# Routing arithmetic of a fused attention and expert kernel: an early scan of the one-hot, a tile table on 80 partitions, and first rows scaled ahead of the base stores

**Profile.** One profiled execution on the slowest core, in us unless ns is written; L12 is line 12 of the kernel. 1 busy time (PEld: TensorE's weight loads), 2 busy tenths in 40 slices (PEclk: granted clock), 3 DMA queues, 4 the chain that ended last, 5 costly groups with the idle time before them and its releaser, 6 DMA issues.

```text
span 398.8 us, 9339 instructions
## 1 busy us (share of the span) xinstructions
PE 355.8 (89%) x3064; PEld 227.8 (57%) x3064; DVE 195.4 (49%) x570; ACT 172.9 (43%) x472; POOL 159.4 (40%) x268
## 2 busy tenths in 40 slices
PE   3977999999999999999999987969998989999780
PEld 2555666777777777776768866423443444344330
DVE  2479899867849769677525871111121112121110
ACT  2268969665665747656543011222323232332310
POOL 6256656422623434223111021343556464656421
PEclk9989999999999999999999998999999999999987
DMA  7420102010199000000018977294567696314950
GB/s 241 157 64 3 44 3 68 29 42 2 42 355 357 27 26 0 26 27 28 3 52 303 357 267 284 66 344 150 137 180 286 228 331 245 96 48 155 370 201 20
DMA packets 23326, 56.47 MB, mean 142 GB/s; under 512 B 7275, under 2 KB 14461, under 8 KB 19968
## 3 DMA queue, kind: packets, MB, share of 16 engines
q1 hardware_dynamic: 16704, 48.59, 34.2%
q0 software_dynamic: 2880, 6.31, 5.1%
q10 hardware_dynamic: 3712, 1.22, 1.2%
HBM read 149.94 MB, written 6.82 MB: 393 GB/s over the span
## 4 chain that ended last, share of the span: by engine, by line
PE 32%; issue 28%; DVE 16%; POOL 16%; ACT 5%; DMA 1%; POOLq 1%; DVEq 0%; ACTq 0%
PE ps L647 8%; POOL xs L500 5%; POOL attT L508 5%; PE ps L653 5%; PE ps L574 4%; PE ps L589 3%; POOL pool_carrier L489 3%; POOL out L515 3%; PE ps L628 2%; DVE arena L1116 2%; PE ps L599 2%; ACT arena L922 2%; DVE den L1125 2%; PE ps L774 2%; PE ps L614 1%
## 5 line engine op out<-in xcount | busy, mean ns | idle before, releaser
L447 POOL TENSOR_TENSOR arena<-arena,rden 128x308 f32<-128x308 f32 x64 | 44.7, 700 | 94.9 <-DVE rden L1129 94.2
L922 ACT ACTIVATE arena<-arena,negtop 128x77 f32<-128x77 f32 x256 | 70.6, 350 | 20.7 <-DVE negtop L1121 20.7
L1342 DVE TENSOR_TENSOR act_g<-act_g,ps 128x512 f32<-128x512 f32 x20 | 13.8, 688 | 92.2 <-PE ps L849 92.2
L489 POOL TENSOR_TENSOR pool_carrier<-neghalf 1x1 f32<-1x1 f32 x60 | 11.0, 183 | 87.7 <-DVE qT L1349 49.6
L849 PE MATMUL ps<-own,qT 128*32 128x512 f32 x320 | 38.1, 618 | 5.6 <-DMA own<-w_experts 4.7
L599 PE MATMUL ps<-ident,arena 128*77 128x128 f32 x256 | 40.5, 285 | 2.0 <-ACT arena L930 2.0
L849 PE MATMUL ps<-arena,qT 128*32 128x512 f32 x320 | 38.1, 619 | 3.7 <-DMA arena<-w_experts 3.5
L647 PE MATMUL ps<-xn2T,w_gu 128*128 (+1 forms) x160 | 39.5, 390 | 0.6 <-ACT xn2T L935 0.6
L599 PEld LDWEIGHTS ps<-ident,arena 128*77 128x77 f32 x256 | 30.1, 151 | 10.5 <-issue 6.6
L647 PEld LDWEIGHTS ps<-xn2T,w_gu 128*128 128x128 f32 x160 | 28.8, 190 | 10.0 <-issue 5.8
L1025 ACT ACTIVATE qT<-ps 128x256 f32<-128x256 f32 x20 | 7.7, 383 | 59.7 <-PE ps L838 59.7
(11 more groups left out here) (145 smaller groups left out, 588.0 us busy)
## 6 DMA issues: line engine op xcount, KB each, us to landing
own<-w_experts SPq DMA_DIRECT2D x44, 1024.0 KB
arena<-w_experts SPq DMA_DIRECT2D x44, 1024.0 KB
own<-w_experts SPq DMA_DIRECT2D x44, 512.0 KB
arena<-w_experts SPq DMA_DIRECT2D x44, 512.0 KB
arena<-x SPq DMA_DIRECT2D x8, 256.0 KB, 2.9
rows<-xn_now SPq DMA_DIRECT2D x7, 256.0 KB, 2.7
base<-x SPq DMA_DIRECT2D x5, 256.0 KB, 2.1
arena<-w_qkvoT SPq DMA_DIRECT2D x4, 256.0 KB, 5.1
```

Of the source, the lines that this page charges most:

```text
L447: pool.tensor_tensor(prob[k][:, :, :], prob[k][:, :, :], rden[k][:, :].rearrange("p (h o) -> p h o", o=1).to_broadcast([P, HU, K]), ALU.mu ...
L922: ins = act.activation(prob[k][:, h, :], prob[k][:, h, :], ACT.Exp, bias=negtop[k][:, h:h + 1])
```

**Old kernel.**

| | us |
|---|---|
| median of 3 runs (394.04, 400.36, 402.77) | 400.36 |
| profiled execution, device time | 400.48 |
| its span, first to last instruction | 398.8 |
| busy: TensorE, VectorE, ScalarE, GpSimd | 355.8, 195.4, 172.9, 159.4 |

**Task.**

```python
logits = x @ w_router.T
_, top_idx = jax.lax.top_k(logits, 1)
mask = jax.nn.one_hot(top_idx, E).sum(axis=1)
scores = jax.nn.sigmoid(logits) * mask
masked_inputs = scores.T[:, :, None] * x[None, :, :]
gate_up = jnp.einsum('eth,ehf->etf', masked_inputs, gate_up_proj)
gate, up = jnp.split(gate_up, 2, axis=-1)
expert_out = jnp.einsum('etf,efh->eth', up * jax.nn.silu(gate), down_proj)
shared = jax.nn.silu(x @ w_gate.T) * (x @ w_up.T) @ w_down.T
out = shared + expert_out.sum(axis=0)
```

**Change tried.** The one-hot is laid out expert by expert ([128, 16 experts, 16 token tiles]). VectorE scans it at once (`upto`, semaphore `upto_ready`). The counts become a sum of two products in one accumulation: `not_before` (-1 where `before` had 0) times the one-hot, plus `ones` times the scanned one-hot. A small product of `ones` with the last column of each expert's scan gives running totals (`seen_e`), from which slots and `upto_e` follow. The comparison with tile starts puts the 80 tiles on 80 partitions (`le_p`, `tile_p`), and a product with the identity (`find_tiles`) turns the result into a row on one partition. `find_tiles` stands in gate_up(1, 0), `find_tokens` in gate_up(1, 1) instead of gate_up(2, 0). The slot offsets are added (`moved`, `mine`) ahead of the tile code. hidden_out(1, 0) and (1, 1) follow at_tile and token. On ScalarE the base stores of batches 5 and 6 come after scale_rows(0) and read_xsT(0). GpSimd makes three more constants at the start. The diff, with declarations, semaphores and constant counts left out:

```diff
             pool.memset(neghalf[:, :], -0.5).then_inc(const_ready, 1)
-            pool.wait_ge(const_base, 2)
+            pool.memset(not_before[:, :], 0.0).then_inc(const_base, 1)
+            pool.wait_ge(const_base, 3)
...
-            pool.affine_select(out=before[:, :], in_=ones[:, :], compare_op=ALU.is_gt, fill=0.0,
+            pool.affine_select(out=not_before[:, :], in_=not_before[:, :], compare_op=ALU.is_gt, fill=-1.0,
                                base=0, pattern=[[1, P]], channel_multiplier=-1).then_inc(const_ready, 1)
...
+            pool.iota(tile_end[:, :], pattern=[[0, 1]], base=0, channel_multiplier=TS,
+                      allow_small_or_imprecise_dtypes=True).then_inc(const_ready, 1)
+            pool.memset(seen_e[:, 0:1], 0.0).then_inc(const_ready, 1)
...
             pe.wait_ge(onehot_ready, 1)
-            oh = onehot[:, :, :].rearrange("p t e -> p (t e)")
-
-            pe.matmul(ps[:, bank_cnt, 0:NTT * E], before[:, :], oh, start=True, stop=True)
-            pe.matmul(ps[:, bank_cnt, NTT * E:2 * NTT * E], ones[:, :], oh, start=True, stop=True).then_inc(cnt_psum, 1)
+            counts = ps[:, bank_cnt, 0:NTT * E]
+            seen_at, tiles_at = NTT * E, NTT * E + E
+
+            pe.matmul(counts, not_before[:, :], onehot[:, :, :].rearrange("p e t -> p (e t)"), start=True, stop=False)
+            pe.wait_ge(upto_ready, 1)
+            pe.matmul(ps[:, bank_tok, seen_at:seen_at + E], ones[:, :], upto[:, :, NTT - 1], start=True, stop=True).then_inc(seen_psum, 1)
+            pe.matmul(counts, ones[:, :], upto[:, :, :].rearrange("p e t -> p (e t)"), start=False, stop=True).then_inc(cnt_psum, 1)
+
+            def find_tiles():
+
+                pe.wait_ge(tile_p_ready, 1)
+                pe.matmul(ps[0:1, bank_tok, tiles_at:tiles_at + NT], tile_p[:, :], ident[0:NT, 0:NT], start=True, stop=True).then_inc(tile_psum, 1)
+
...
-            gate_up(1, 0, False)
+            gate_up(1, 0, False, find_tiles)
             down(0, 0, True)
-            gate_up(1, 1, False)
-            gate_up(2, 0, False, find_tokens)
+            gate_up(1, 1, False, find_tokens)
+            gate_up(2, 0, False)
             down(1, 1, True)
             gate_up(2, 1, False)
...
-            for g in range(NE, B - 1):
-                store_base(g)
-
...
             scale_rows(0, 0, 0)
             read_xsT(0)
-            store_base(B - 1)
+            for g in range(NE, B):
+                store_base(g)
...
-            dve.tensor_tensor(onehot[:, :, :], over_t(rank_rev[:, :]), over_e(top_w[:, :]), ALU.is_equal).then_inc(onehot_ready, 1)
+            dve.tensor_tensor(onehot[:, :, :].rearrange("p e t -> p t e"), over_t(rank_rev[:, :]), over_e(top_w[:, :]),
+                              ALU.is_equal).then_inc(onehot_ready, 1)
+            dve.wait_ge(onehot_ready, 1)
+            flat = lambda a: a[:, :, :].rearrange("p e t -> p (e t)")
+            dve.tensor_tensor_scan(flat(upto), ones[:, 0:1].to_broadcast([P, E * NTT]), flat(onehot), 0.0, ALU.mult, ALU.add).then_inc(upto_ready, 1)
...
-            dve.wait_ge(cnt_psum, 1)
...
-            step(dve.tensor_copy(tot[:, :, :], all_))
-            step(dve.tensor_tensor_scan(flat(upto), ones[:, 0:1].to_broadcast([P, E * NTT]), flat(tot), 0.0, ALU.mult, ALU.add))
-            step(dve.tensor_tensor(prev[:, :, :], upto[:, :, :], tot[:, :, :], ALU.subtract))
-            step(dve.tensor_reduce(n_e[:, :], tot[:, :, :], AX_X, ALU.add))
-            step(dve.tensor_scalar(n_up[:, :], n_e[:, :], float(TS - 1), None, ALU.add))
+            dve.wait_ge(seen_psum, 1)
+            step(dve.tensor_copy(seen_e[:, 1:E + 1], ps[:, bank_tok, seen_at:seen_at + E]))
+            step(dve.scalar_tensor_tensor(n_up[:, :], seen_e[:, 1:E + 1], float(TS - 1), seen_e[:, 0:E], ALU.add, ALU.subtract))
             step(dve.tensor_scalar(slots_e[:, :], n_up[:, :], -TS, None, ALU.bitwise_and))
             step(dve.tensor_tensor_scan(upto_e[:, :], ones[:, 0:E], slots_e[:, :], 0.0, ALU.mult, ALU.add))
-
+            step(dve.tensor_scalar(le_p[:, :], upto_e[0:NT, :], tile_end[0:NT, 0:1], None, ALU.is_le))
+            dve.tensor_reduce(tile_p[:, :], le_p[:, :], AX_X, ALU.add).then_inc(tile_p_ready, 1)
             hidden_out(0, 1, 0)
-            step(dve.tensor_tensor(le[:, :, :], upto_e[0:1, :].rearrange("p (o e) -> p o e", o=1).to_broadcast([1, NT, E]),
-                                   tile_lo[0:1, :].rearrange("p (j o) -> p j o", o=1).to_broadcast([1, NT, E]), ALU.is_le))
-            step(dve.tensor_reduce(tile_f[:, :], le[:, :, :], AX_X, ALU.add))
...
+            step(dve.tensor_tensor(prev_e[:, :], upto_e[:, :], slots_e[:, :], ALU.subtract))
+            step(dve.tensor_tensor(adj[:, :], prev_e[:, :], seen_e[:, 0:E], ALU.subtract))
+            dve.wait_ge(cnt_psum, 1)
+            step(dve.tensor_tensor(moved, ps[:, bank_cnt, 0:NTT * E].rearrange("p (e t) -> p e t", e=E),
+                                   adj[:, :].rearrange("p (e o) -> p e o", o=1).to_broadcast([P, E, NTT]), ALU.add))
+            step(dve.tensor_tensor(mine, moved, onehot[:, :, :], ALU.mult))
+            dve.wait_ge(tile_psum, 1)
...
-            step(dve.tensor_tensor(prev_e[:, :], upto_e[:, :], slots_e[:, :], ALU.subtract))
-            step(dve.tensor_tensor(adj[:, :], prev_e[:, :], prev[:, :, 0], ALU.subtract))
-            dve.tensor_tensor(off[:, :, :], cnt, prev[:, :, :].rearrange("p e t -> p t e"), ALU.add).then_inc(route_step, 1)
-            steps[0] += 1
-            hidden_out(1, 0, 1)
-            dve.wait_ge(route_step, steps[0])
-            step(dve.tensor_tensor(pick[:, :, :], off[:, :, :], over_t(adj[:, :]), ALU.add))
-            step(dve.tensor_tensor(off[:, :, :], pick[:, :, :], onehot[:, :, :], ALU.mult))
-            step(dve.tensor_reduce(slot_f[:, :], off[:, :, :], AX_X, ALU.add))
+            step(dve.tensor_reduce(slot_f[:, :], mine.rearrange("p e t -> p t e"), AX_X, ALU.add))
...
-            hidden_out(1, 1, 1)
+            hidden_out(1, 0, 1)
             dve.wait_ge(tok_psum, 1)
             dve.tensor_scalar(token[:, :], ps[:, bank_tok, 0:NSTEP], float(T), None, ALU.add).then_inc(token_ready, 1)
+            hidden_out(1, 1, 1)
```

More of the change, by code:

```diff
@@ L87, in xattn_moe @@
         ones = sb("ones", [P, P])
-        before = sb("before", [P, P])
+        not_before = sb("not_before", [P, P])
         headblk = sb("headblk", [P, HC])
@@ L158, in xattn_moe @@
         top_w = sb("top_w", [P, NTT])
-        onehot = sb("onehot", [P, NTT, E])
+        onehot = sb("onehot", [P, E, NTT])
         eneg = sb("eneg", [P, NTT])
         eneg1 = sb("eneg1", [P, NTT])
-        tot = spread[:, 0 * NTT * E:1 * NTT * E].rearrange("p (e t) -> p e t", e=E)
         upto = spread[:, 1 * NTT * E:2 * NTT * E].rearrange("p (e t) -> p e t", e=E)
-        prev = spread[:, 2 * NTT * E:3 * NTT * E].rearrange("p (e t) -> p e t", e=E)
-        n_e = sb("n_e", [P, E])
+        seen_e = sb("seen_e", [P, E + 1])
+        tile_end = sb("tile_end", [P, 1])
+        le_p = sb("le_p", [NT, E])
+        tile_p = sb("tile_p", [NT, 1])
         n_up = sb("n_up", [P, E], I32)
@@ L178, in xattn_moe @@
         at_tile = sb("at_tile", [P, NTT, NT], F16)
-        le = spread[0:1, 4 * NTT * E:4 * NTT * E + NT * E].rearrange("p (j e) -> p j e", j=NT)
-        tile_f = sb("tile_f", [1, NT])
         tile_c = sb("tile_c", [1, NL, TPS])
@@ L226, in xattn_moe @@
         cnt_psum, places_ready, tile_e_ready = sem("cnt_psum"), sem("places_ready"), sem("tile_e_ready")
+        upto_ready, seen_psum, tile_p_ready, tile_psum = sem("upto_ready"), sem("seen_psum"), sem("tile_p_ready"), sem("tile_psum")
         tok_psum, token_ready, score_stored = sem("tok_psum"), sem("token_ready"), sem("score_stored")
@@ L385, in _ @@
                                base=0, pattern=[[-HD, HC]], channel_multiplier=1).then_inc(const_base, 1)
-            pool.wait_ge(const_base, 3)
+            pool.wait_ge(const_base, 4)
             pool.affine_select(out=headblk[:, :], in_=headblk[:, :], compare_op=ALU.is_gt, fill=0.0,
@@ L403, in _ @@
             pool.wait_ge(zero_ready, 1)
-            pool.wait_ge(const_ready, 12 + NL)
+            pool.wait_ge(const_ready, 14 + NL)
             pool.tensor_tensor(halfblk[:, :], headblk[:, 0:HU], headblk[:, HU:HC], ALU.add).then_inc(const_base, 1)
             pool.wait_ge(bqk_in, 16)
-            pool.wait_ge(const_base, 4)
-            pool.wait_ge(const_ready, 12 + NL)
+            pool.wait_ge(const_base, 5)
+            pool.wait_ge(const_ready, 14 + NL)
             pool.tensor_scalar(bq_scaled[:, :], b_qk[:, 0, :], SCALE, None, ALU.mult).then_inc(bq_ready, 1)
@@ L1216, in _ @@
             ln1_stats(0, 0)
-            dve.wait_ge(const_ready, 12 + NL)
+            dve.wait_ge(const_ready, 14 + NL)
             read_mask(0, 0)
@@ L1273, in _ @@
             hidden_out(0, 0, 0)
-            dve.wait_ge(cnt_psum, 1)
-            cnt = ps[:, bank_cnt, 0:NTT * E].rearrange("p (t e) -> p t e", t=NTT)
```

(14 more changed lines are left out.)

**Predicted.** TensorE's waits before the expert loop and the half clock behind them were taken as the bound. Their removal summed to 5.2 us, cut to 4.0 by a late score store: 400.48 - 4.0 = 396.5, range 392.0 to 401.0.

**Outcome.** The kernel now needs 0.9% less time.

| | before | changed |
|---|---|---|
| median of 20 executions | 397.76 us | 393.22 us |
| lowest, highest | 394.04, 402.77 | 390.95, 395.31 |
| profiled execution, its span | 400.48, 398.8 | 395.31, 393.3 |

The ratio is 0.991, 95% interval 0.9885 to 0.9934: 2.6 to 4.6 us faster, within 2% and inside the forecast's range. Two things went otherwise than the forecast had them: the score store did not come late, and so the changed stage won 5.1 us in the profiled execution, not 4.0. The interval does not reach the 5.1 us; what is known of the rest stands under "The bound".

The account below looks back on a forecast made before the run.

Parts of the forecast that it names:

- The bound: TensorE ahead of the expert loop: waits of 1.95 and 2.4 us, then half clock in down(2); the loop moves as a whole.
- The likeliest time: Whole kernel: profiled 400.48 us less 4.0 gives 396.5; forecast case given 45%.
- VectorE's chain: VectorE from one-hot to token products: step_word 3.5 us earlier, at_tile at 228.8 instead of 234.6.
- TensorE's chain: TensorE before the expert loop: no wait for find_tiles or find_tokens, 0.3 us added, hidden_out(2, 1) late next by 0.7.
- ScalarE's order: ScalarE's queue: scaling goes ahead of three base stores, so it no longer waits for VectorE's addition, part of 2.93 us idle.
- The score store: DMA before the gathers: new weights close most of the gap; score lands about 239 instead of 230.4, gain 4.0 not 5.2.
- the first rival: Score stored in time, by small transfers bunching or new loads 0.3 us later: whole 5.2 us gained, 395.3; 27%.
- turn for turn: DMA engines: the score's 4-byte packets alternate one for one with weight packets; the last 35 take nine to ten us.
- the late gather: Gathered rows land at 243.5 after the late score; transposes at 244.15, down(2) at 244.5, a wait of 1.6 us.
- the half clock: TensorE in down(2): 1.2 GHz behind the 2.4 us wait; without a long wait 1.64 us is gained.
- A wait that moves but stays: Gather lands near 245, TensorE waits over 2.4 us and the clock falls again: 399.0; 20%.
- the slower one: Score lands after about 241.5, outlasting the loads, and the gather comes late: put at +2 us, 402.5; 8%.

Follow-up runs that it names:

- e5: The changed kernel with 1.5 MB of loads that nothing reads behind the second set of usual weights; ratio 1.0116, all ten times 401.38 to 405.25 us.
- e8: The kernel before with only the start edited, first layer norm applied before the first mask is read; ratio 0.9977, median 396.68 us.
- e1: The kernel before with base stores of batches 5 and 6 moved after scale_rows(0) and read_xsT(0), routing untouched; ratio 0.9939, median 396.5 us against 398.8.
- e4: The changed kernel without find_tiles, tile table compared and counted on one partition as before; ratio 0.9888 from four executions, stage 35.85 us.
- e2: The changed kernel with base stores of batches 5 and 6 back ahead of scale_rows(0); ratio 0.9934, stage 35.40 us.
- e3: The changed kernel with a 1 MB load that nothing reads behind the second set of usual weights; median 400.75 us, seven of ten 399.28 to 403.65.
- e6: The kernel of e3 once more, for a second profile; profiled execution 393.18 us, stage 32.13 us.

**Why the prediction was right, and where it was not.**

**The bound.** Right: two waits and one spell of half clock ahead of a loop that moves as a whole. In the profiled executions the first expert product came 4.0 us earlier (252.05 to 248.02), the span ended 5.5 earlier. The stage gave 5.1, the later start took 1.1 of it, and most of the rest came back at the loop's first weight wait, 2.3 instead of 3.4; that wait was 2.3 to 3.9 in the twelve profiles. From the first expert product to the end of the span they took 143.6 to 147.1 us, e5 with its late loop 143.6 (400.6 - 256.96): the loop moves as a whole, but only to within some three us.

The likeliest time, 396.5, was 3.3 above the measured median. 2.6 of that is where the sum began, a median of three executions, 400.36, where twenty gave 397.76.

The time gained, 2.6 to 4.6 us, is less than the stage's 5.1, and the record does not show where the rest goes. The length of the stage is not a matter of the one execution: e8, profiled at 395.98, has 37.23 with the old routing too. What the record does show is a later start: in kernels with the start unaltered, the router's first product came at 213.2 and 214.8 us with the old routing (e1, before) and at 214.1 to 216.9 in the seven profiles with the new one. The three constants that the prediction counted as nothing are not the reason: GpSimd's step behind them began at 5.56 instead of 5.52. In the changed profile the mask was, with a wait of 3.66 us instead of 1.06. Two profiles against seven are too few to call this the kernel's doing.

**VectorE's chain.** Right to 0.1 us: step_word 3.5 earlier, at_tile 5.8. The strided steps, put at nothing, cost 0.17 and 0.14. By e4 the table on 80 partitions is worth 3.7 us of the stage, clock included.

**TensorE's chain.** Right: find_tiles and find_tokens had no wait, and what was late next was hidden_out(2, 1), 0.63 for 0.7. From the router's first product to the end of gate_up(2, 1) (239.90 + 3.62 = 243.52) it took 27.6 us where it took 29.3 (244.14 - 214.81), as in the forecast's sum (242.5 - 214.81 = 27.7).

**ScalarE's order.** Right that the 2.4 us wait was the store's (e1, e2). Wrong in that the 1.64 us of half clock were booked to that wait, and in that a wait of 1.95 was taken as too short to bring it on. e1, e4 and e8 show the same spell behind 1.94 to 2.38 us of waiting for at_tile. A spell came behind one of the two waits, never behind both (before, e8), and which one it was differed between the two. For the whole change the sum was the same, since both waits go; for its halves it was not.

**The score store.** This is the step that failed, though the forecast's range held: "In the changed kernel they are issued 3.5 earlier, at 227.1, and run from 228.5. So most of the gap is gone". The issue moved as said, to 12.3 us after the router's first product (228.21 - 215.89) from 15.8. But in the changed profile the new weights' packets did not run in numbers before 230, which is 229 in the time of the profile before, and the usual weights were as good as through at 229, which is 228: the gap was misjudged at both ends by some half a us. It stayed about 1 us wide, and the score landed after 11.1 us. The prediction had said that 0.3 us more of a gap would decide this; it was a close call and came out as the first rival, which had 27%, in the form of new loads that come later: e5 shows that small packets did not pass the weights in bunches. Its time was 395.3 and the profiled one 395.31; to that digit it is luck, since a start 1.1 later and a loop that took 1.5 less lie in it, and that execution is the longest of its twenty. One term was left out besides. The score was issued 0.9 us later than before, counted from the router's first product (4.64 after 3.76), which the forecast had as 0.7 in VectorE's chain and not in this sum; it made the close call closer. While the first new load started up, 66 small packets went beside 14 weight packets (230 to 231), more than turn for turn, as the forecast had allowed. The terms behind the step hold: turn for turn (e5), the late gather, the half clock. They needed only the gap closed. In the changed kernel the store is what releases the gathers; it has 9.6 us of cover until the scaling (242.32 - 232.71), of which the gather itself needs up to 6.7.

**The other rivals.** A wait that moves but stays, and the slower one decided by a score that lands after about 241.5: neither came, but e5 shows the latter as a mechanism, with GpSimd's wait for the score ending at 245.7, for 1.2% slower than before.

**What to carry to other kernels.**

Ask of a transfer made of very small pieces not how many bytes it has but what else is in the queues while it runs: here 8 KB landed after 11 to 14 us where the weight loads had a gap and after 26 where added loads left none. Work that is made early could close a gap by which an unrelated small store had been passing; in this change it moved the gap and did not close it. When two waits precede one spell of half clock, price the spell once and expect to keep it until the last long wait is gone; the halves of a change, each measured alone, then add up to less than the whole. And compare two profiles from an event that both have ahead of the change, since the start alone put the router's first product of these kernels anywhere from 213.1 to 216.9 us.

**What was not expected of the hardware.**

The clock fell to 1.2 GHz (granted 0.50) behind a wait of 1.94 us in e8 and of 1.95 in e1, and not behind the 1.95 of the kernel before; it did not fall behind 2.40 in e8 and did in e2. So the length of the wait alone did not decide. The loop's first weight wait shows it within one kernel, in the TensorE timelines of e3 and then of e6, two executions of the same kernel:

```profile
263.03 3.64 PE L867 MATMUL ps<-own,qT 128*32 128x512 f32 x32 [2.70 <-DMA own<-w_experts]
```

```profile
260.22 5.00 PE L867 MATMUL ps<-own,qT 128*32 128x512 f32 x32 [2.70 <-DMA own<-w_experts]
```

The wait is the same, and one of the two lost 1.4 us behind it. What decides was not found.

In e3's profile the new weights were issued from 229.2 on, behind a filler whose packets ran until 232, and still SyncE's queue ran thin between the two, which let 1350 small packets through: a queue that is full by its list of issues can have a gap at a change from one load to the next.

And the first mask, 77 KB, landed anywhere between 4.3 and 8.0 us after the same issue.
